# Routed weights of runs 2 to 7: issued with or without a wait for a gathered block

### Which function is being tuned?

```python
h = einsum('bg,egp->bep', x, weight * mask) + bias          # 64 x 16 x 128, 1024 tokens
h = h + attn(layernorm(h))
t = layernorm(h).reshape(1024, 128)
hs = gelu(einsum('td,nfd->ntf', t, sw1) + sb1)              # 2 shared experts, F = 512
shared = einsum('ntf,ndf->td', hs, sw2) + sb2.sum(axis=0)
probs = softmax(t @ gate_w.T + gate_b)                      # 8 routed experts
top_v, top_i = top_k(probs, 2)
hr = gelu(einsum('td,efd->etf', t, rw1) + rb1)
oe = einsum('etf,edf->etd', hr, rw2) + rb2
out = h + shared + einsum('etd,te->td', oe, cw)             # cw: top_v at top_i
```

### What was edited?

The wait of SyncE for the gather of block b - 2 ahead of the weights of runs 2 to 7 is taken out. Their loads are issued one after another as soon as the expert numbers are known and read. The wait for a free buffer from run 8 on stays.

```diff
             eng.wait_ge(experts_known, 1)
             for b in range(1, NB):
                 e = eng.value_load(e_at[0:1, b:b + 1], min_val=0, max_val=NR - 1)
-                if 2 <= b < WRING:
-                    eng.wait_ge(gathered[b - 2], 16)
                 after(eng, y_ready, b - WRING + 1)
                 eng.dma_start(w[:, b % WRING, :], routed[bass.ds(e, 1)].rearrange("a p c -> (a p) c"))\
                     .then_inc(w_loaded[b % WRING], 16)
```

### Where does the old version spend its time?

How to read it: one execution, slowest core, us unless ns; L and a number is a source line. 1 busy time by engine, 2 the same in 40 slices (tenths; PEclk the granted TensorE clock), 3 DMA queues, 4 the chain that set the end, 5 groups by cost and what they waited for, 6 DMA issues and landing times.

```text
span 216.1 us, 3196 instructions
## 1 busy us (share of the span) xinstructions
PE 174.4 (81%) x1061; PEld 103.0 (48%) x1061; DVE 143.3 (66%) x248; ACT 57.8 (27%) x150; POOL 48.0 (22%) x73
## 2 busy tenths in 40 slices
PE   0199977777777777777888988999999997999993
PEld 0023211111111111111227785587999986999673
DVE  0699888888888888888995888895217342232224
ACT  2000000000000000000005876585245764666430
POOL 7000000000000000000020120006757777575500
PEclk9999999999999999999999999999999999999999
DMA  6999999999999999999993002004799999972153
GB/s 222 358 420 425 423 421 425 421 425 425 425 425 421 423 425 420 423 425 420 405 341 113 0 2 97 3 0 135 236 314 388 400 360 338 367 239 78 36 196 107
DMA packets 13886, 64.42 MB, mean 298 GB/s; under 512 B 2361, under 2 KB 4025, under 8 KB 9129
## 3 DMA queue, kind: packets, MB, share of 16 engines
q1 hardware_dynamic: 11650, 60.93, 71.6%
q0 software_dynamic: 1248, 2.56, 3.5%
q10 hardware_dynamic: 976, 0.79, 1.1%
HBM read 61.71 MB, written 2.56 MB: 297 GB/s over the span
## 4 chain that ended last, share of the span: by engine, by line
PE 43%; DMA 36%; DVE 11%; DVEq 2%; ACT 2%; issue 2%; POOL 1%; SPq 0%; POOLq 0%; ACTq 0%
DMA ring<-tiles_dram 30%; PE psum L918 10%; DVE ring L288 8%; PE psum L1089 7%; PE psum L1021 7%; PE psum L1029 6%; PE psum L1100 6%; DMA rest_tile<-rest_dram 3%; DMA t_rows<-t_dram,src 3%; DVEq L867 2%; PE psum L958 2%; PE psum L952 2%; PE psum L983 1%; DVE rest_tile L288 1%; PE psum L1041 1%
## 5 line engine op out<-in xcount | busy, mean ns | idle before, releaser
L288 DVE TENSOR_TENSOR ring<-ring 128x2048 f32<-128x2048 f32 (+2 forms) x44 | 89.7, 2058 | 13.1 <-DMA ring<-tiles_dram 13.0
L918 PE MATMUL psum<-ring 128*64 128x512 f32 x312 | 77.0, 617 | 23.2 <-DVE ring L288 23.0
L918 PEld LDWEIGHTS psum<-ring 128*64 128x64 f32 x312 | 20.0, 139 | 80.9 <-DVE ring L288 54.5
L550 ACT ACTIVATE g<-psum,w 128x128 f32<-128x128 f32 x92 | 26.3, 368 | 24.0 <-PE psum L1089 24.0
L462 ACT ACTIVATE h_rows<-psum 128x512 f32<-128x512 f32 x1 | 0.6, 597 | 111.4 <-PE psum L918 111.4
L438 POOL DMA_INDIRECT y_dram<-y_rows,dst x23 | 22.7, 989 | 13.5 <-DVE y_rows L842 9.5
L1089 PE MATMUL psum<-tb,w 128*128 128x128 f32 x184 | 24.6, 277 | 0.4 <-DVE tb L835 0.2
L1100 PE MATMUL psum<-w,g 128*128 128x128 f32 x184 | 24.4, 275 | 0.5 <-ACT g L550 0.5
L288 POOL TENSOR_TENSOR ring<-ring 128x512 f32<-128x512 f32 x1 | 1.7, 1721 | 102.9 <-DMA ring<-tiles_dram 102.9
L1089 PEld LDWEIGHTS psum<-tb,w 128*128 128x128 f32 x184 | 22.3, 192 | 1.1 <-issue 0.7
L1100 PEld LDWEIGHTS psum<-w,g 128*128 128x128 f32 x184 | 22.4, 192 | 0.7 <-DVE y_rows L842 0.7
(11 more groups left out here) (154 smaller groups left out, 115.9 us busy)
## 6 DMA issues: line engine op xcount, KB each, us to landing
ring<-tiles_dram SPq DMA_DIRECT2D x37, 1120.0 KB, 11.8
w<-routed_dram SPq DMA_DIRECT2D x23, 578.0 KB, 6.1
sw<-shared_dram SPq DMA_DIRECT2D x2, 512.0 KB, 12.1
ring<-tiles_dram SPq DMA_DIRECT2D x3, 256.0 KB, 10.7
ring<-tiles_dram SPq DMA_DIRECT2D x1, 608.0 KB, 10.7
ring<-tiles_dram SPq DMA_DIRECT2D x1, 512.0 KB, 11.6
t_dram<-h_rows SPq DMA_DIRECT2D x2, 256.0 KB, 2.0
y_dram<-y_rows,dst POOLq DMA_INDIRECT x23, 3.6
```

Of the source, the lines that this page charges most:

```text
L288: return eng.tensor_tensor(w, w, m, ALU.mult)
L550: n = eng.activation(g[:, b % 2, cols], banks[b % 2][:, cols], ACT.Gelu, bias=w[:, b % WRING, B1 + fb:B1 + fb + 1])
L918: return eng.matmul(banks[n // 2][el * B:(el + 1) * B, :], tile[0:parts, P:W0], tile[0:parts, c:c + 512], start=start, stop=stop)
```

### How long did it take before?

| | before |
|---|---|
| time, median of 3 (lowest to highest) | 217.84 us (217.16 to 218.1) |
| profiled execution: time, span | 217.9 us, 216.1 us |
| TensorE matmul busy | 174.4 us (81%) |
| VectorE busy | 143.3 us (66%) |
| ScalarE busy | 57.8 us (27%) |
| GpSimd busy | 48.0 us (22%) |
| weight loads of the routed runs by SyncE | x23, 578.0 KB each, 6.1 us from issue to landing (median) |
| weights of run 1 issued, last run's weights issued | 146.9 us, 190.4 us |
| clock granted to TensorE | 0.998 of full |

### What was expected?

The prediction took TensorE's back-to-back matmuls as the bound where the change acts. It summed +0.5 to +1.5 us early and -0.5 to -1.0 us late to about +0.3 us, giving 218.1 us, range 216.7 to 220.0 us.

### Faster or slower?

The kernel now needs 0.78% more time.

The changed kernel took 219.48 us (median of 11; 218.31 to 220.7), the kernel before 217.72 us (median of 11) beside it: a ratio of 1.0078, 95% interval 1.0053 to 1.0104. It is slower by 1.7 us (1.2 to 2.3 us). Of the executions of the kernels told further down, one, of the kernel with one wait put back, took 295.76 us at a mean granted clock of 0.583; what is said of that kernel rests on the other four.

What follows compares the result with a forecast made beforehand.

Steps and rivals of the forecast that it cites:

- early loss: At the first gathers: unpaced weight loads share the DMA engines and delay a gather TensorE needs, +0.5 to +1.5 us.
- earlier weights buy nothing directly: At TensorE: no weight load is waited for, so having weights 2 to 7 earlier gives no direct gain.
- loads unpaced by gathers fill the DMA engines: From about 147 us: six 578 KB loads share engines with first gathers; block 2 0.5 us late, deeper queue 1 to 1.5.
- The 5.96 us of a late gather among full engines: Gather time with full DMA engines, taken from the late gather as an estimate for the crowded start too.
- Block 0 was said to hold its 2.0 us of slack: At gather 0, issued at 147.35 us and taking 3.6 us: 2.0 us of slack, so it should hold.
- an early delay is passed on in full: GpSimd's unbroken row of gathers and scatters starts with the first result, so the late gather's issue takes the whole delay.
- the emptied DMA queue shortens the late gather by 0.5 to 1.0 us: After 160 us: 2.0 us of idle DMA time used early shortens the queue; late gather lands sooner, -0.5 to -1.0 us.
- no difference: Whole kernel: about +0.3 us, not measurable; within 0.5% given a chance of 0.45.
- the strongest rival of the prediction: First gathers held behind a queue of five or six weights, costing 2 us or more: 220.0 us; no separate chance given.

Runs made afterwards that it cites:

- run 7: Not a follow-up: a run inside the kernel with its own weights load; weights of runs 1 to 7 issued 146.9 to 159.7 us before, 147.1 to 154.2 us after.

### Why was the prediction right on the early loss and wrong in its sum?

The main cause of the slowdown: without the waits SyncE sends the weights of runs 2 and 3 (578 KB each, one load every 1.2 us) before the gather of block 1 is issued or along with it. The DMA engines are then full (share 0.93 from 148 to 152 us, 0.51 before), gather 1 takes 6.7 us in place of 4.1, and the transpose of block 1 starts 0.96 us later than TensorE was ready for it; TensorE was the limit there and did not wait before. Freeing only the weights of runs 2 and 3 gave the whole loss (219.72 us, ratio 1.0098); keeping only the wait before the weights of run 2, and freeing the rest, gave 218.27 us (1.0029); with the six unwaited loads cut to 72 KB each the kernel took 217.94 us (1.0004). So it is bytes, and those sent up to gather 1.

Point by point:

- That earlier weights buy nothing directly: right. TensorE waited for no weights in either trace.
- That loads unpaced by gathers fill the DMA engines and an early gather, that of block 2, comes 0.5 to 1.5 us too late: right in kind, and the size fits (0.96 us, 1.2 us with the slower restart) partly by luck. The wrong block was named: block 2 had the least slack (0.6 us) and block 1 1.7 us, but gather 1 was lengthened by 2.6 us and gather 2 by 1.4 us, so block 1 ran out first. Gather 2, landing at 157.14 us, would by itself have been 0.84 us late (its transpose stood at 156.08 us before, and the traces lie 0.22 us apart); the lateness of block 1 hides it. The 5.96 us of a late gather among full engines, taken as the estimate for the early ones, was too short: by it block 1 would have been only 0.15 us late; gather 1 took 6.7 us. Block 0 was said to hold its 2.0 us of slack; gather 0 grew by 1.8 us and just held it, and with only two weights freed it did not (a wait of 0.61 us).
- That an early delay is passed on in full: right. With 1.12 us of spare matmuls on TensorE at that point and no DMA changed, the kernel took 219.39 us (+2.2 us, 1.4 to 3.0), with 2.46 us of them 221.13 us (+3.2 us, 2.6 to 3.9). GpSimd's row of alternating gathers and scatters starts with the first result and has no idle time over 0.31 us in it (14.63 us from the first scatter to the last gather before, 14.64 us after), so its last gather went out 1.4 us later in the changed kernel too.
- That the emptied DMA queue shortens the late gather by 0.5 to 1.0 us: wrong, and this is the step that failed. It took 6.00 us after and 5.96 us before. The engines did become idle earlier (share 0.41 from 160 to 164 us, 0.98 before), but the idle time is spent there and not carried on: with the early loads cut to an eighth and a share of 0.29 in that stretch the late gather still took 5.81 us. Its neighbours are weights that wait for results of earlier runs: in both kernels three went out about 1.2 us apart around it (175.9, 177.0 and 178.2 us before; 177.4, 178.4 and 179.6 us after). That these set its 6 us is read from the traces, not tested alone.

So of the two terms behind the forecast sum of +0.3 us the second, -0.5 to -1.0 us for the late gather, measured nothing (6.00 against 5.96 us): with it at zero the early term alone, 0.5 to 1.5 us, gives 218.3 to 219.3 us, and 1.7 us were measured. The time lay in the range (216.7 to 220.0 us), but "no difference" had the largest chance, and a difference of 0.78% was found. Of the 1.7 us, 1.2 us are traced to block 1. The lower clock told below was seen in two of the eleven executions and moves the median little (219.46 us without them); the rest, about half a microsecond, is not explained by a run.

On the sharing itself the Trainium skill, in "DMA: Bandwidth & Descriptors", section "Queues, rings and completion order", says that each DMA engine takes its queues in turn, a packet at a time. By that rule a gather on GpSimd's queue is slowed by the weights in flight and is not held behind all that SyncE has queued. The trace agrees so far: the gather of block 5 was issued at 154.73 us, 0.56 us after the weights of run 7, and landed at 161.3 us, 1.7 us before them; and the strongest rival of the prediction, gathers stuck behind five or six weights at 220.0 us, did not come about.

### What carries over to other kernels?

A wait that looks needless may be a throttle. Before it is taken out, look at what small, urgent transfer is issued in the same microseconds, and compare its slack at the engine that needs it with what it takes when the DMA engines are full: all such transfers, not just the one with the least slack. And idle DMA time used early is worth something later only if the later transfers would otherwise queue behind the same bytes; where they are paced by results, it is not.

### What did the runs show of the hardware?

- For a gather it matters what is issued ahead of it: gather 1 took 4.1 us with one load of 578 KB issued ahead of it or with it (3.8 us where the next two followed 1.8 and 3.0 us behind it), 6.7 to 7.4 us with three. With the six unwaited loads at 72 KB gather 2 took 3.3 us, 4.9 us before.
- A wait can cost more than itself, and its length alone does not decide it. In the kernel with 1.12 us of spare matmuls TensorE stood 1.85 us for the late gather, and from about 185 us the granted clock was 0.50, the 1.2 GHz level, until it rose again within the slice from 188 to 189 us: three groups of eight matmuls took 4.31 us, 2.67 us at full clock, and 1.2 us of this reached the end. In the kernel with 2.46 us of spare matmuls it stood 1.96 us at the same place and the clock stayed at 1.00. In the changed kernel the same wait was 1.7 us in the trace with the clock at 1.00, and two of its eleven executions had a mean clock of 0.992 and took 220.63 and 220.7 us. Where those two lost the clock was not traced. The Trainium skill, in "TensorE: Matmul & The Clock Gate", section "What's actually happening", names the two levels, 1.2 and 2.4 GHz, and says that too little recent activity gives the lower one; the fall to 0.50 behind the 1.85 us of idling agrees, and the 1.00 behind 1.96 us shows that one idle stretch of such a length need not bring it.
